# A recommendation model on eight cores: six units of the one-hot product in place of four, and 146 gathers in place of 154

## The chip, the cores and the metric

One Trainium2 chip, all eight cores. Each core works on 256 of the 2048 rows and shares nothing with the others. The time is device microseconds of the slowest core.

## The reference

For each row, 40 history positions of two tables (`emb_seq`, 12500 x 64) are looked up and joined to 128 features; the same for the item. An attention network of three layers scores each position, the scores weigh the history, and a small network of three layers makes one number of it:

```python
mask = seq_inputs[:, :, 0] != 0
seq_embed = concat([emb_seq[i][seq_inputs[:, :, i]] for i in range(2)])
item_embed = concat([emb_seq[i][item_inputs[:, i]] for i in range(2)])
info = concat([q, seq_embed, q - seq_embed, q * seq_embed])    # q: item_embed, repeated
h = sigmoid(info @ att_W1 + att_b1)                            # 512 -> 80
h = sigmoid(h @ att_W2 + att_b2)                               # 80 -> 40
att = softmax(where(mask, (h @ att_Wf + att_bf)[..., 0], NEG_INF))
user_info = einsum('bl,bld->bd', att, seq_embed)
info_all = batch_norm(concat([user_info, item_embed, dense, emb_sparse rows]))
# then prelu(@ ffn_W1), prelu(@ ffn_W2), sigmoid(@ out_W)
```

## The kernel before

A core's 256 rows are two tiles of 128. The rows of `emb_seq` come in two ways.

**Gathers.** GpSimd issues one indirect DMA for each history position, table and tile (`gather`, L406: 128 rows of 64 numbers), with a small `memset` of `idle` (L403) between two of them. There are 154: 4 for the items, 144 for the histories, 6 sparse.

**The one-hot product.** Eight positions of tile 1 (28 to 32, `GROWN`, and 20 to 24, `MIXED`) aren't gathered. Their 16 pairs of position and table form four *units* of 512 columns (4 positions x 128 rows). The tables are loaded by SyncE in 7 pieces of 7 *chunks* (`staged`, `load_piece`); a chunk is 128 pairs of table rows. ScalarE (`copy_batch`, L742 and L743) and VectorE (`split`, L881) split each piece into `high_part` and `low_part` of type float32r, in 28 batches, so that two products keep the precision. For each of 49 chunks VectorE fills a *hot matrix* (`heat`, L873) that has a one where a key falls on this chunk's row, in one of four slots (`HOTS`), and TensorE multiplies (`grow`, L440): 2 tables x 2 parts x 2 units, 8 matmuls of 512 columns, added up in one PSUM bank for each unit. At the end `pick` (L947) keeps the even or the odd row of each pair, and a matmul with `fold` brings it to 128 features.

**The steps.** The attention runs in `COUNT` = 20 steps of mostly four positions: 0 to 9 for tile 0, 10 to 19 for tile 1. In each step TensorE turns the rows (`turn`, L456, into `turned`), ScalarE copies them (`copy_step`, L693), VectorE multiplies them by the item (`product`, L952), TensorE does layer 1 (L462 and L464, into `pre1`), VectorE adds the item's part (`add_item`, L958), ScalarE does a tanh (`tanh1`, L696), TensorE layer 2 (into `pre2`), ScalarE `tanh2` (L699), TensorE the logits (L479). Each engine has its own order, written out by hand, and does it strictly in that order; semaphores join them. Seven chunks are multiplied before step 0, then three in each of steps 0 to 13 (`EARLY_CHUNKS`, `PER_STEP`, `grown_in`). TensorE's order in a step is: turn, a chunk, layer 1, a chunk, layer 2, a chunk, logits. `GROWN_STEP` is 14: there `pick` runs once all chunks are done, and step 14 also handles the grown positions beside its own. Step 15 is the mixed step: its `turn` folds picked units, and TensorE turns its rows back for the weighted sum (`turn_mixed_rows`).

**Around it.** From step 10 on the weights of tile 0 are known; ScalarE multiplies its 40 rows by them in four parts (`weigh_in_place`, L722, steps 10 to 13), VectorE adds each part (`add_quarter`, L994, steps 11 to 14) and joins them (`join_quarters`, L1000, step 14). In step 16 VectorE adds 20 weighted rows of tile 1 (`add_rows`, L1013) ahead of step 17's product. From step 16 on TensorE fills pauses with matmuls on `awake` (`keep_awake`, L598).

## Time and profile before

| | |
|---|---|
| median of 3 runs | 254.51 us (254.16 to 275.31) |
| the profiled execution | 256.85 us; span of its slowest core, core 3: 254.9 us |
| spans of the eight cores | 251.4 to 254.9 us |
| TensorE matmul busy | 212.3 us (83%), 857 instructions |
| VectorE busy | 186.9 us (73%) |
| ScalarE busy | 89.7 us (35%) |
| GpSimd busy | 213.2 us (84%) |
| mean granted clock of TensorE | 0.824 (core 0) to 0.913 (core 4) |

The page gives the busy time of each engine over the whole span, and the chain of work that ended last, followed back from the last instruction. The timeline gives instructions in order of time; the stretches give busy time and granted clock between two moments. Unless a core is named, the rows are core 3's. A busy time of TensorE holds overlapping matmuls, so the distance between two starts tells more than a duration.

### The profile page before, as it was taken

Reading aid. Unit: us, or ns where it says so; the run is one execution under the profiler, and the core shown is the slowest. Engines: PE = TensorE matmul, PEld = TensorE weight load, DVE = VectorE, ACT = ScalarE, POOL = GpSimd, SP = SyncE. Lnnn points to the kernel's source line nnn. Section 1 sums busy time; section 2 is a strip of 40 time slices with the busy share of each in tenths; the row PEclk is TensorE's granted clock in tenths of the full one; section 3 lists DMA queues with packets and bytes.
Section 4 is the critical chain, followed back from the end, with each engine's and each line's share of the span. In section 5 each row is a group of like instructions: output and inputs, shape, how many; then the busy total and the mean of one; then the engine's idle time right before and its main releaser. Section 6 shows DMA issues by size and latency. Waiting matters only on the chain.

```text
span 254.9 us, 2571 instructions; the slowest of 8 cores (251.4 to 254.9 us)
## 1 busy us (share of the span) xinstructions
PE 212.3 (83%) x857; PEld 134.7 (53%) x857; DVE 186.9 (73%) x237; ACT 89.7 (35%) x195; POOL 213.2 (84%) x311
## 2 busy tenths in 40 slices
PE   0848876999999996919999689897997897989995
PEld 0735653667757754516756456564655232624562
DVE  5497989999999996825999959486976327157662
ACT  2441240444342442302442336156617212432543
POOL 3888888888888888888888888888888888888800
PEclk9999999799999998985999978688888667566887
DMA  6961124111511511151111101111111111111200
GB/s 147 257 178 29 22 36 152 22 24 25 166 21 21 163 23 23 21 168 22 22 21 23 21 21 21 24 23 24 21 21 21 21 23 22 24 24 19 23 8 0
DMA packets 7189, 12.35 MB, mean 48 GB/s; under 512 B 2636, under 2 KB 2776, under 8 KB 7176
## 3 DMA queue, kind: packets, MB, share of 16 engines
q0 software_dynamic: 4928, 5.06, 12.5%
q1 hardware_dynamic: 2248, 7.13, 9.2%
q8 instruction: 7, 0.11, 0.2%
q14 instruction: 6, 0.05, 0.1%
HBM read 12.18 MB, written 0.00 MB: 48 GB/s over the span
## 4 chain that ended last, share of the span: by engine, by line
POOL 67%; issue 13%; PE 11%; DVE 4%; ACT 2%; DMA 2%; DVEq 0%
POOL hist L406 44%; POOL idle L403 21%; PE pre L464 2%; PE pre L462 2%; POOL items L406 2%; PE mid L479 1%; ACT hidden L696 1%; PE mid L469 1%; DMA raw<-index 1%; DMA hist<-table,idx 1%; DVE quarter_sum L994 1%; DVE pre L958 1%; PE grown L500 1%; PE turned L456 1%; PE ffn L598 1%
## 5 line engine op out<-in xcount | busy, mean ns | idle before, releaser
L406 POOL DMA_INDIRECT hist<-table,idx x144 | 136.9, 951 | 23.7 <-issue 23.7
L873 DVE TENSOR_SCALAR hot<-rel 128x2049 fp32r<-128x2049 bf16 x49 | 110.1, 2276 | 0.0
L403 POOL MEMSET idle<- 128x384 uint8 x153 | 66.6, 435 | 0.1
L440 PE MATMUL grown<-hot,high_part 128*128 128x512 f32 x98 | 51.1, 521 | 7.9 <-DVE low_part L881 3.8
L440 PE MATMUL grown<-hot,low_part 128*128 128x512 f32 x98 | 41.8, 426 | 0.0
L696 ACT ACTIVATE hidden<-pre,half_b 80x512 f32<-80x512 f32 (+1 forms) x20 | 13.2, 662 | 53.2 <-DVE pre L958 43.1
L440 PEld LDWEIGHTS grown<-hot,high_part 128*128 128x128 f32 x98 | 20.2, 206 | 22.1 <-issue 19.3
L952 DVE TENSOR_TENSOR prod_t<-turned,item_t 128x512 f32<-128x512 f32 (+1 forms) x20 | 13.2, 662 | 25.1 <-ACT hist_t L693 18.9
L693 ACT COPY hist_t<-turned 128x512 f32<-128x512 f32 (+1 forms) x20 | 11.2, 562 | 48.5 <-PE turned L456 32.2
L742 ACT COPY sums<-staged 128x448 f32<-128x448 f32 x28 | 15.0, 536 | 37.4 <-DVE low_part L881 24.6
L456 PE MATMUL turned<-packed,hist 128*128 128x128 f32 x72 | 14.0, 324 | 15.4 <-DMA hist<-table,idx 15.4
L462 PE MATMUL pre<-hist_t,w_hist 128*80 128x512 f32 (+1 forms) x40 | 25.1, 715 | 1.5 <-ACT hist_t L693 1.5
L464 PE MATMUL pre<-prod_t,packed 128*80 128x512 f32 (+1 forms) x40 | 22.7, 652 | 3.8 <-DVE prod_t L952 3.8
L958 DVE TENSOR_TENSOR pre<-pre,item_part 80x512 f32<-80x512 f32 (+1 forms) x20 | 13.3, 664 | 16.2 <-PE pre L464 15.9
L440 PEld LDWEIGHTS grown<-hot,low_part 128*128 128x128 f32 x98 | 20.3, 207 | 4.8
L440 PE MATMUL ffn<-hot,low_part 128*128 128x512 f32 x49 | 21.0, 428 | 0.0
L440 PE MATMUL spare<-hot,high_part 128*128 128x512 f32 x49 | 20.9, 426 | 0.0
L440 PE MATMUL spare<-hot,low_part 128*128 128x512 f32 x49 | 20.8, 425 | 0.0
L881 DVE TENSOR_TENSOR low_part<-sums,high_part 128x448 fp32r<-128x448 f32 x28 | 17.2, 614 | 4.9 <-ACT high_part L743 4.9
L440 PE MATMUL ffn<-hot,high_part 128*128 128x512 f32 x49 | 20.7, 422 | 0.0
L456 PEld LDWEIGHTS turned<-packed,hist 128*128 128x128 f32 x72 | 10.1, 173 | 16.8 <-DMA hist<-table,idx 16.1
L464 PEld LDWEIGHTS pre<-prod_t,packed 128*80 128x80 f32 x40 | 6.5, 172 | 19.1 <-DVE prod_t L952 9.6
(190 smaller groups left out, 256.0 us busy)
## 6 DMA issues: line engine op xcount, KB each, us to landing
staged<-table SPq DMA_DIRECT2D x7, 896.0 KB
hist<-table,idx POOLq DMA_INDIRECT x144
packed<-weights SPq DMA_DIRECT2D x1, 480.5 KB
raw<-index SPq DMA_DIRECT2D x1, 129.0 KB, 2.4
sparse_rows<-sparse_table,idx POOLq DMA_INDIRECT x6
hist<-key_index SPq DMA_DIRECT2D x1, 72.0 KB, 2.3
items<-table,idx POOLq DMA_INDIRECT x4
y<-dense_t SPq DMA_DIRECT2D x2, 1.0 KB
```

The costliest lines, as they stand in the source:

```text
L403: filler = nc.gpsimd.memset(idle[:, turn % (2 * IDLE_RUN), :], 0)
L406: gp.indirect_dma_start(rows, None, source, bass.IndirectOffsetOnAxis(ap=column, axis=0)).then_inc(landed, 16)
L440: last = nc.tensor.matmul(grown_of[u][:, 0:GROWN_COLS], rows, hot[:, c % HOTS, u * GROWN_COLS:(u + 1) * GROWN_COLS], start=(c == 0 and par ...
L456: last = nc.tensor.transpose(turned[:, j * P:(j + 1) * P], hist[:, t, (first + j) * D:(first + j + 1) * D], ident)
L462: nc.tensor.matmul(pre1[0:A1, cols], w1_hist[:, :], hist_t[:, cols], start=True, stop=False)
L464: nc.tensor.matmul(pre1[0:A1, cols], w1_prod, prod_t[:, cols], start=False, stop=True).then_inc(layer1_done, 1)
L696: return nc.scalar.activation(to, source, ACT.Tanh, scale=0.5, bias=half_b1[:, :])
L742: nc.scalar.copy(remainder, given)
L873: nc.vector.tensor_scalar(hot[:, c % HOTS, 0:REL_ROWS * REL_COLS].rearrange("p (r x) -> p r x", r=REL_ROWS), rel[:, :, 0:REL_COLS], float( ...
L881: nc.vector.tensor_tensor(low_part[k][:, n, :, :].rearrange("p c e -> p (c e)")[:, cols], remainder, high_part[k][:, n, :, :].rearrange("p ...
L952: return nc.vector.tensor_tensor(to[:, 0:size * P].rearrange("p (l b) -> p l b", b=P), source[:, 0:size * P].rearrange("p (l b) -> p l b", ...
L958: return nc.vector.tensor_tensor(columns, columns, item_part[:, t * P:(t + 1) * P].unsqueeze(1).broadcast_to([A1, size, P]), ALU.add)
```

## The change

A third group of positions, 16 to 20 of tile 1, is taken from the gathers (8 fewer: 146) and given to the product: six units, 12 matmuls for each chunk. `MIXED` has two groups; step 14 is now (16, 20), step 15 (20, 24), and both fold picked units.

Six units take six PSUM banks. So for steps 0 to 13 the one bank `turned` holds, one after another, the turned rows, layer 1, layer 2 and the logits of a step; VectorE takes the logits out (`take_logits`) before the next `turn`.

The hot matrix is made in two ways. For four units VectorE fills a bf16 matrix (`hot16`, two slots), and ScalarE casts its 2048 columns to float32r (`cast`). For the other two VectorE fills float32r directly, 1024 columns. Three casts stand in ScalarE's order in each step, ten before step 0.

In the start, all spreading of keys (`spread_odd`, `copy_odd`, the new `relate`) is done before the first product, and 8 batches in place of 6 are split before step 0. `staged` has two buffers in place of three, and `picked` lies in them. `pick` handles the mixed units first. `weigh_in_place` moves to steps 12 to 15, `add_quarter` to 13 to 16, `join_quarters` to 16, in front of `add_rows`; `copy_user(0)` moves to 17, the batch norm's square root to step 2, its VectorE part to step 9.

The diff, cut to its core:

```diff
-        self.MIXED = (20, 24)
+        self.MIXED = ((20, 24), (16, 20))
...
-    STAGED, HOTS = 3, 4
+    STAGED, HOTS, HOTS16 = 2, 4, 2
     GROWN_SIZE = s.GROWN[1] - s.GROWN[0]
     GROWN_COLS = GROWN_SIZE * P
 
-    UNIT_TABLES = (0, 1, 0, 1)
+    UNIT_TABLES = (0, 1, 0, 1, 0, 1)
     UNITS = len(UNIT_TABLES)
     KEYS = UNITS * GROWN_COLS
 
-    REL_ROWS, REL_COLS = 3, -(-KEYS // 3)
+    CAST_UNITS = 4
+    CAST_COLS = CAST_UNITS * GROWN_COLS
+    DIRECT_PITCH = GROWN_COLS + 8
+
+    REL_ROWS, REL_COLS = 3, -(-CAST_COLS // 3)
...
-    EARLY_BATCHES, BATCHES_PER_STEP = 6, 2
+    EARLY_BATCHES = 2 * NB * 2
+    BATCHES_OF_STEP = {0: 8, 1: 10, 3: 12, 4: 14, 5: 16, 6: 18, 7: 20, 8: 22, 10: 24, 11: 26}
...
+    FIRST_SUM = FIRST_1 + 2
...
+        def pre1_of(i):
+
+            return late_pre if i >= GROWN_STEP else turned
+
+        def pre2_of(i):
+
+            return mid if i >= GROWN_STEP else turned
+
+        def logits_at(i):
+            t, first, size = STEPS[i]
+            return logits[:, t, first:first + size] if i >= GROWN_STEP else turned[:, N // 2:N // 2 + size]
+
+        def picked_of(u):
+
+            flat = staged[u // 3][:, :, :, :].rearrange("p n c e -> p (n c e)")
+            return flat[:, u % 3 * GROWN_COLS:(u % 3 + 1) * GROWN_COLS]
+
+        def hot_of(slot, u):
+            first = u * GROWN_COLS if u < CAST_UNITS else CAST_COLS + (u - CAST_UNITS) * DIRECT_PITCH
+            return hot[:, slot, first:first + GROWN_COLS]
...
-                    sp.wait_ge(hot_used, (piece - STAGED + 1) * PER_PIECE)
+                    sp.wait_ge(low_part_ready, (piece - STAGED + 1) * 2 * NB)
...
-            def grow(c):
+            def grow_table(c, n):
 
                 piece, at = divmod(c, PER_PIECE)
                 k = piece % STAGED
-                if at == 0:
-                    pe.wait_ge(piece_landed[k], 16 * (piece // STAGED + 1))
-
-                pe.wait_ge(low_part_ready, 2 * NB * piece + (NB if at < PER_PIECE // 2 else 2 * NB))
-                pe.wait_ge(hot_ready, c + 1)
+                if n == 0:
+
+                    pe.wait_ge(low_part_ready, 2 * NB * piece + (NB if at < PER_PIECE // 2 else 2 * NB))
+                    pe.wait_ge(hot_cast, c + 1)
+                    pe.wait_ge(hot_ready, c + 1)
+                for part, rows in enumerate((high_part[k][:, n, at, :], low_part[k][:, n, at, :])):
+                    for u in range(n, UNITS, NB):
+                        last = nc.tensor.matmul(grown_of[u][:, 0:GROWN_COLS], rows, hot_of(c % HOTS, u),
+                                                start=(c == 0 and part == 0), stop=(c == CHUNKS - 1 and part == 1))
+                if n == NB - 1:
+                    last.then_inc(hot_used, 1)
+
+            def grow(c):
                 for n in range(NB):
-                    for part, rows in enumerate((high_part[k][:, n, at, :], low_part[k][:, n, at, :])):
-                        for u in range(n, UNITS, NB):
-                            last = nc.tensor.matmul(grown_of[u][:, 0:GROWN_COLS], rows, hot[:, c % HOTS, u * GROWN_COLS:(u + 1) * GROWN_COLS],
-                                                    start=(c == 0 and part == 0), stop=(c == CHUNKS - 1 and part == 1))
-                last.then_inc(hot_used, 1)
+                    grow_table(c, n)
...
+                if 0 < i <= GROWN_STEP:
+                    pe.wait_ge(logits_taken, i)
+                if i in MIXED_STEPS:
+
+                    pe.wait_ge(picked_ready, i - GROWN_STEP + 1)
                     for n in range(NB):
-                        last = nc.tensor.matmul(turned[n * E:(n + 1) * E, :], fold, picked[:, NB + n, :], start=True, stop=True)
+                        last = nc.tensor.matmul(turned[n * E:(n + 1) * E, :], fold, picked_of(MIXED_STEPS[i] + n), start=True, stop=True)
...
+                pre = pre1_of(i)[0:A1, cols]
                 pe.wait_ge(step_copied, i + 1)
-                nc.tensor.matmul(pre1[0:A1, cols], w1_hist[:, :], hist_t[:, cols], start=True, stop=False)
+                if i < GROWN_STEP:
+
+                    pe.wait_ge(product_ready, i + 1)
+                nc.tensor.matmul(pre, w1_hist[:, :], hist_t[:, cols], start=True, stop=False)
                 pe.wait_ge(product_ready, i + 1)
-                nc.tensor.matmul(pre1[0:A1, cols], w1_prod, prod_t[:, cols], start=False, stop=True).then_inc(layer1_done, 1)
+                nc.tensor.matmul(pre, w1_prod, prod_t[:, cols], start=False, stop=True).then_inc(layer1_done, 1)
...
-                todo = grown_in(i)
+                todo = [(c, n) for c in grown_in(i) for n in range(NB)]
                 if i <= EARLY_TURN:
                     turn(i)
-                for c in todo[0:1]:
-                    grow(c)
+                for c, n in todo[0:2]:
+                    grow_table(c, n)
...
-                for c in todo[1:2]:
-                    grow(c)
+                for c, n in todo[2:3]:
+                    grow_table(c, n)
...
-                for c in todo[2:]:
-                    grow(c)
+                for c, n in todo[3:5]:
+                    grow_table(c, n)
                 keep_awake(i, 1)
                 if i < EARLY_TURN or i == COUNT - 1:
                     logits_of(i)
+                for c, n in todo[5:]:
+                    grow_table(c, n)
...
+            def cast(c):
+
+                act.wait_ge(hot16_ready, c + 1)
+                if c >= HOTS:
+                    act.wait_ge(hot_used, c - HOTS + 1)
+                nc.scalar.copy(hot[:, c % HOTS, 0:CAST_COLS], hot16[:, c % HOTS16, 0:CAST_COLS]).then_inc(hot_cast, 1)
+
+            copy_batch(1)
+            cast(0)
+            copy_batch(2)
+            cast(1)
+            copy_batch(3)
+            cast(2)
+            cast(3)
...
+                ahead = grown_in(i + 1)
                 if first_batch is not None:
-                    copy_batch(second_batch)
+                    copy_batch(first_batch)
+                for c in ahead[0:1]:
+                    cast(c)
 
...
+                for c in ahead[2:]:
+                    cast(c)
+                if FIRST_SUM <= i < FIRST_SUM + SUM_STEPS:
+                    weigh_in_place(range((i - FIRST_SUM) * SUM_ROWS, (i - FIRST_SUM + 1) * SUM_ROWS))
+                if i == GROWN_STEP + 3:
...
+            def relate(u):
+
+                dve.wait_ge(pairs_spread, u + 1)
+                first = (u - CAST_UNITS) * GROWN_COLS
+                nc.vector.tensor_scalar(rel_direct[:, first:first + GROWN_COLS], grown_of[u][:, 0:GROWN_COLS], lane_key, None,
+                                        ALU.add).then_inc(direct_read, 1)
+
             def copy_odd(u):
 
                 dve.wait_ge(odd_spread, u + 1)
-                nc.vector.tensor_copy(key_odd[:, u * GROWN_COLS:(u + 1) * GROWN_COLS], odd_of[u][:, 0:GROWN_COLS]).then_inc(odd_copied, 1)
+                nc.vector.tensor_copy(key_odd[:, u * GROWN_COLS:(u + 1) * GROWN_COLS], grown_of[u][:, 0:GROWN_COLS]).then_inc(odd_copied, 1)
+
+            def grown_columns(flat):
+                return flat.rearrange("p (u b) -> p u b", b=GROWN_COLS)
 
             def heat(c):
 
+                if c >= HOTS16:
+                    dve.wait_ge(hot_cast, c - HOTS16 + 1)
+                nc.vector.tensor_scalar(hot16[:, c % HOTS16, 0:REL_ROWS * REL_COLS].rearrange("p (r x) -> p r x", r=REL_ROWS),
+                                        rel[:, :, 0:REL_COLS], float(c), None, ALU.is_equal).then_inc(hot16_ready, 1)
                 if c >= HOTS:
                     dve.wait_ge(hot_used, c - HOTS + 1)
-                nc.vector.tensor_scalar(hot[:, c % HOTS, 0:REL_ROWS * REL_COLS].rearrange("p (r x) -> p r x", r=REL_ROWS),
-                                        rel[:, :, 0:REL_COLS], float(c), None, ALU.is_equal).then_inc(hot_ready, 1)
+                nc.vector.tensor_scalar(hot[:, c % HOTS, CAST_COLS:].rearrange("p (u x) -> p u x", x=DIRECT_PITCH)[:, :, 0:GROWN_COLS],
+                                        grown_columns(rel_direct[:, :]), float(c), None, ALU.is_equal).then_inc(hot_ready, 1)
...
+                for n in reversed(range(0, UNITS, NB)):
+                    for u in range(n, n + NB):
+                        cols = slice(u * GROWN_COLS, (u + 1) * GROWN_COLS)
+                        last = nc.vector.scalar_tensor_tensor(picked_of(u), key_odd[:, cols], upper, grown_of[u][:, 0:GROWN_COLS],
+                                                              ALU.is_equal, ALU.mult)
+                    last.then_inc(picked_ready, 1)
...
+            def take_logits(i):
+
+                t, first, size = STEPS[i]
+                dve.wait_ge(logits_done, i + 1)
+                nc.vector.copy_predicated(logit[:, t, first:first + size], kept[:, t, first:first + size], logits_at(i)).then_inc(logits_taken, 1)
...
+                for c in ahead[0:1]:
+                    heat(c)
                 if first_batch is not None:
                     split(first_batch)
-                for c in ahead[0:-2]:
-                    heat(c)
                 if i == 0:
                     dve.wait_ge(item_part_ready, 1)
                 if i == COUNT - 1:
                     add_rows(2, 1, PART_B[0], range(PART_B[0] + 4, PART_B[0] + 6))
                 add_item(i)
+                for c in ahead[1:2]:
+                    heat(c)
                 if second_batch is not None:
                     split(second_batch)
-                for c in ahead[-2:-1]:
-                    heat(c)
-                for c in ahead[-1:]:
-                    heat(c)
+                if i < GROWN_STEP:
+                    for c in ahead[2:]:
+                        heat(c)
+                    take_logits(i)
...
-                if FIRST_1 < i <= FIRST_1 + SUM_STEPS:
-                    add_quarter(i - FIRST_1 - 1)
                 if i == GROWN_STEP:
-                    join_quarters()
                     dve.wait_ge(sum_step, 1)
                     diagonal(0)
+                if FIRST_SUM < i <= FIRST_SUM + SUM_STEPS:
+                    add_quarter(i - FIRST_SUM - 1)
+                if i == FIRST_SUM + SUM_STEPS:
+                    join_quarters()
```

## Rows read from the trace of the kernel before

**Rows 1.** The page: shares of the chain of work that ended last, by engine.
```profile
POOL 67%; issue 13%; PE 11%; DVE 4%; ACT 2%; DMA 2%; DVEq 0%
```

**Rows 2.** The page's groups: count | busy us, mean ns | idle before, releaser.
```profile
L873 DVE TENSOR_SCALAR hot<-rel 128x2049 fp32r<-128x2049 bf16 x49 | 110.1, 2276 | 0.0
...
L952 DVE TENSOR_TENSOR prod_t<-turned,item_t 128x512 f32<-128x512 f32 (+1 forms) x20 | 13.2, 662 | 25.1 <-ACT hist_t L693 18.9
```

**Rows 3.** Timeline of core 3's TensorE, one step (start us, us, line, operation).
```profile
59.98 0.64 PE L456 MATMUL turned<-packed,hist 128*128 128x128 f32 x4
...
60.68 0.40 PE L440 MATMUL ffn<-hot,high_part 128*128 128x512 f32 x1
...
62.10 0.39 PE L440 MATMUL spare<-hot,low_part 128*128 128x512 f32 x1
...
68.99 0.64 PE L456 MATMUL turned<-packed,hist 128*128 128x128 f32 x4
```

**Rows 4.** The same timeline on core 0, one step.
```profile
62.90 0.73 PE L456 MATMUL turned<-packed,hist 128*128 128x128 f32 x4
...
63.72 0.43 PE L440 MATMUL ffn<-hot,high_part 128*128 128x512 f32 x1
...
65.30 0.43 PE L440 MATMUL spare<-hot,low_part 128*128 128x512 f32 x1
...
73.20 0.73 PE L456 MATMUL turned<-packed,hist 128*128 128x128 f32 x4
```

**Rows 5.** Stretches, cores 0, 3, 7: PE, PEld, DVE, ACT, POOL, clock, DMA.
```profile
50.00:70.00 20.00, 20.00 (x79) 13.99 (x80) 17.96 (x15) 7.24 (x15) 17.85 (x27) 0.81 0.22 59
...
50.00:70.00 20.00, 19.98 (x95) 13.95 (x94) 19.52 (x15) 7.54 (x15) 17.85 (x27) 1.00 0.29 68
...
120.00:140.00 20.00, 20.00 (x80) 13.90 (x79) 17.31 (x14) 7.40 (x14) 17.85 (x27) 0.81 0.12 23
```

**Rows 6.** Timeline of GpSimd: gather 1 and gather 113 of the histories.
```profile
10.62 0.95 POOL L406 DMA_INDIRECT hist<-table,idx  x1 [0.16 <-issue]
...
184.06 0.95 POOL L406 DMA_INDIRECT hist<-table,idx  x1 [0.17 <-issue]
```

**Rows 7.** Timeline of VectorE and ScalarE in the start.
```profile
13.63 2.28 DVE L873 TENSOR_SCALAR hot<-rel 128x2049 fp32r<-128x2049 bf16 x1
...
36.48 0.54 ACT L742 COPY sums<-staged 128x448 f32<-128x448 f32 x1 [0.69 <-issue]
...
37.42 0.58 ACT L693 COPY hist_t<-turned 128x512 f32<-128x512 f32 x1
```

**Rows 8.** Groups of ScalarE by line and shape: count | busy us, mean ns.
```profile
L696 ACT ACTIVATE hidden<-pre,half_b 80x512 f32<-80x512 f32 x18 | 12.3, 684 | 52.7 <-DVE pre L958 43.1 <-issue 9.6
L722 ACT ACTIVATE hist<-hist,weight 128x128 f32<-128x128 f32 x40 | 12.1, 389 | 0.0
...
L696 ACT ACTIVATE hidden<-pre,half_b 80x256 f32<-80x256 f32 x2 | 0.9, 470 | 0.5 <-issue 0.5
```

**Rows 9.** Timeline of the first microseconds: VectorE's indices, GpSimd's first gather.
```profile
3.69 0.24 DVE L843 TENSOR_SCALAR wrap<-raw 128x166 f32<-128x166 int32 x1
...
4.05 1.19 POOL L406 DMA_INDIRECT items<-table,idx  x1 [3.60 <-DVE idx L847]
```

**Rows 10.** Timeline from the last product on, steps 14 to 17.
```profile
195.05 0.43 PE L440 MATMUL spare<-hot,low_part 128*128 128x512 f32 x1
...
197.31 0.75 PE L456 MATMUL turned<-packed,hist 128*128 128x128 f32 x4 [1.42 <-DMA hist<-table,idx]
...
209.99 2.35 DVE L994 TENSOR_REDUCE quarter_sum<-hist 128x128 f32<-128x1280 f32 x1
...
213.50 0.68 DVE L952 TENSOR_TENSOR prod_t<-turned,item_t 128x512 f32<-128x512 f32 x1
...
227.32 4.74 DVE L1013 SCALAR_TENSOR_TENSOR sums<-hist,weight,sums 128x128 f32<-128x128 f32 x18
...
231.97 0.68 DVE L952 TENSOR_TENSOR prod_t<-turned,item_t 128x512 f32<-128x512 f32 x1
```

164 lines of the change are left out of this document (84 added, 80 removed).

## The prediction

> **What bounds the kernel now.** I read the chain that ended last first. Two thirds of it is GpSimd, gather after gather [rows 1], so one is tempted to price the change as eight gathers fewer. That chain leaves GpSimd at step 14, though: the gathers of step 14 land and `turn(14)` starts at 197.31 us, and from there to 254.9 the chain is TensorE, VectorE and ScalarE handing the steps on to each other [rows 10]. So two numbers make the time: when step 14 can start, and how long the rest takes.
>
> The gathers run at (184.06 - 10.62) / 112 = 1.549 us each [rows 6], 12.39 us for a step of eight. `turn(i)` of a step can't come before its gathers, so GpSimd's period is 12.39 us. The other engines' period is seen where they lag behind the gathers. On core 3, with a granted clock of 1.00, `turn` comes at 59.98 and again at 68.99: 9.01 us [rows 3, 5]. On core 0, where the clock granted over that stretch is 0.81 of full (full is the 2.4 GHz level; 0.81 is a mean between the two levels), it comes at 62.90 and 73.20: 10.30 us, with TensorE busy all 20.00 of 20 us [rows 4, 5]. Both are below 12.39, so these engines catch up, then wait for gathers. TensorE's margin is 2 to 3.4 us a step.
>
> **The change, part by part.**
>
> *Products.* Each of 49 chunks now takes 12 matmuls of 512 columns in place of 8. One costs (62.10 - 60.68) / 6 = 0.237 us at full clock [rows 3] and (65.30 - 63.72) / 6 = 0.263 us at 0.81 [rows 4]. A step holds 3 chunks, so 12 more matmuls: 9.01 + 12 x 0.237 = 11.85 us at full clock, 10.30 + 12 x 0.263 = 13.46 us at 0.81. Nothing hides them: TensorE is already full in these steps. The margin over 12.39 is gone in one case and nearly gone in the other, and a late start is never caught up.
>
> *Order within a step.* `turned` now also holds pre1, pre2 and the step's logits, so `layer1` waits for the product and `turn(i + 1)` for `take_logits(i)`. The first is hidden behind chunk c0 (12 matmuls, 2.8 us, against the copy's 0.58 and the product's 0.66 [rows 2, 7]); the second behind the last half chunk, 6 matmuls, 1.4 us, against a VectorE operation of about 0.2. Between layer 1 and layer 2 stand 6 matmuls in place of 8, 1.4 to 1.6 us, against `add_item`, tanh 0.68 [rows 8] and hand-offs, some 1.6: I add 0.1. Periods: 11.95 and 13.56 us.
>
> *Hot matrices.* A 2049-column fill with float32r output takes 2.28 us now [rows 2]. The bf16 fill is bounded above by that. A tensor_scalar of 166 columns took 0.24 us [rows 9], about half a cycle a column, which for 2048 columns gives 1.2 us with its fixed part; I take 1.2. The direct part (1024 columns) lies between 0.65 (same rate) and 1.2 (half of 2.28); I take 0.7. VectorE then has 3 x 1.9 + 2 x 0.6 + 2 x 0.7 = 8.3 us a step, below either period; at the upper ends it has 3 x 3.5 + 2.6 = 13.1, below 13.56 still. The Trainium skill (VectorE: DVE Perf Modes, The perf-mode tier table) puts a 2048-element bf16 tensor_scalar in SBUF at 693 ns. With that instead of 1.2 the step would stay as it is, TensorE being the longer, and only the start would gain some 1 us.
>
> *Casts.* New on ScalarE, 2048 columns each. Tanh rows of 256 and 512 columns give (684 - 470) / 256 = 0.836 ns a column [rows 8]; 0.684 + 1536 x 0.00084 = 1.97, less some for plain copies: 1.88 us (1.8 to 2.0). Three a step, 5.6 us, with copies and activations 9.3 us, below 12: hidden in the steps. Not hidden in the start.
>
> *The start.* Before, `heat(0)` begins at 13.63 and `copy_step(0)` at 37.42 [rows 7]. Now VectorE does two `relate` and six `copy_odd` (0.6 to 0.7 each) ahead of `heat(0)`: some 4.2 us later, 17.8; fill and cast put the first product at 21. ScalarE's queue then holds seven batch copies (a pair costs 37.42 - 36.48 = 0.94 to 1.03 [rows 7], 7.2 us), ten casts (18.8) and the two item copies (0.75) in front of `copy_step(0)`: 26.7 us from 13.2. To this come its waits: 4.8 for `heat(0)`, 5.5 for the items turned and multiplied behind products 0 to 3, 3.9 for VectorE's subtractions between the batches. `copy_step(0)` starts at 54.2, 17 us later than before. Product, layer 1 (2.1 at 0.81), `add_item`, tanh: layer 2 of step 0 at 59.4 (59.0 at full clock).
>
> *End of the products.* Thirteen periods later comes layer 2 of step 13, then 18 matmuls, layer 2 and the logits: 5.65 us at 0.81, 4.95 at full clock. The square root's two table loads, now in step 2, and `weigh_in_place` in step 12 hold `copy_step` back by more than its cover, 0.5 us at the long period, 1.5 at the short one. At 0.81: 59.4 + 176.3 + 5.65 + 0.5 = 241.8. At full clock: 59.0 + 155.4 + 4.95 + 1.5 = 220.8. Before, the last product starts at 195.05 and has its 0.26: 195.3 [rows 10].
>
> *The rest.* Before: 254.9 - 195.3 = 59.6 us. It is not shortened by fewer gathers, as no step after 14 waits for one. Changed in it: a quarter sum and then two picks ahead of the fold of step 14, and four more transposes before `grown_fold` where 2 us of landing stood: +2.0. Step 14 loses the join (213.50 - 209.99 - 2.35 = 1.2 with the diagonal [rows 10]): -1.0. `weigh_in_place` (ten of forty that took 12.1 us [rows 8]: 3.0) now stands in step 15 before the grown units' tanh, whose logits TensorE needs before `turn(16)`: +3.0. A quarter sum of 2.35 and the join move into step 16, ahead of `add_rows`, which already ran up to `product(17)` (227.32 + 4.74 against 231.97 [rows 10]): +3.4. Sum +7.4: 67.0 us.
>
> *Sum.* 241.8 + 67.0 = 308.8 us of span. This profiled execution took 256.85 us for a span of 254.9, 1.95 outside it, and lies 2.3 above the median of 254.51. In terms of that median: 308.8 + 1.95 - 2.34 = 308.4. At full clock 220.8 + 67.0 gives 287.4.
>
> **Which clock.** The time is that of the slowest core. Core 0 has 0.81 all through 50 to 70 us, and core 7 has it over 120 to 140 with TensorE busy 20.00 of 20 us [rows 5]. With half as many products again there is more such work on every core, so I expect at least one core at 0.81 for nearly the whole product stage.
>
> **The rivals.**
> - *TensorE sets the period, one core at 0.81 throughout* (forecast, 0.60): 308 us.
> - *The same with full clock on every core* (0.22): 287 us. Core 3 had 1.00 while it was as busy, which speaks for it; cores 0 and 7 speak against it [rows 5]. Mixtures lie between.
> - *The direct fill blocks GpSimd* (0.08). GpSimd's first gather took 1.19 us beside VectorE's small tensor_scalars, against 0.95 later [rows 6, 9]. If each of 49 fills cost GpSimd 0.7 us, step 13 would land at 185 + 34 = 219, after the 207 of the full-clock case but before the 231 of the other. It decides only above 1 us a fill; at 1.5 us, landing 259, end 259 + 11 + 67 = 337 us. Below nothing it can't cost: a gather has no more to gain than its 0.95. The Trainium skill (SBUF — State Buffer, Who interferes with whom) says that a VectorE operation in a two-port mode and a GpSimd operation exclude each other for a whole instruction. By that rule with the lower price it would be hidden here at 0.81 and worth some 7 us more at full clock.
> - *The start and the tail hide more than I count* (0.05), both at full clock: ScalarE's queue 5 us shorter, half of the 7.4: 278 us.
> - *Gathers still set the end* (0.05, the other side): eight fewer give 8 x 1.549 = 12.4 us, 242 us. It needs a TensorE period well under 9 us, so that steps wait for gathers again and step 13 is done soon after its landing at 185. Twelve matmuls at 0.237 speak against it; even with no stall, 49 x 12 x 0.237 = 139 us of products, 14 x 3.3 us for the rest of the steps (9.01 - 24 x 0.237) and a start some 3 us behind `heat(0)`'s old 13.63 end at 202, after 195.3.
>
> **How the numbers follow.** Predicted 308 us. The range takes in the full-clock case and, above, a 0.4 us longer period with slower casts: 285 to 321 us, about 0.85 of the chance. A difference of 2% is about what a measurement of this kernel can tell. Slower holds the first four cases: 0.95. Of the last, 0.03 is a gain that the later start and tail mostly eat (same) and 0.02 is faster.
>
> **What would show it.** `copy_step(0)` near 54 us; `turn` to `turn` near 13.5 us on a core at 0.81 and 12 at full clock; `turn` no longer waiting for a DMA in steps 1 to 13; the last product at 221 to 242; 67 us behind it; GpSimd done near 230 and off the chain; matmuls still 0.237 or 0.263 apart. The prediction fails if the period is under 11 us, or if the last product ends before 205.

## The result, and the profile after

The changed kernel takes 286.94 us (median of 4 runs, 286.51 to 287.17) against 255.04 us before (4 runs): ratio 1.126, 95% interval 1.122 to 1.131, slower by 31.9 us. One of the four runs before fell in a slow state and took 275.31 us; the ratio leaves such runs out, and against the median of the other three, 254.51, the difference is 32.4 us. The profiled execution took 286.51 us for a span of 284.6 on core 6.

The page of the kernel after (the group rows have the columns of [rows 2]):

```profile
span 284.6 us, 3197 instructions; the slowest of 8 cores (282.9 to 284.6 us)
...
PE 244.7 (86%) x1079; PEld 163.8 (58%) x1081; DVE 179.0 (63%) x305; ACT 178.1 (63%) x245; POOL 220.9 (78%) x295
...
PEclk9999979979999999999999999999999989688697
...
PE 62%; DVE 17%; ACT 14%; DMA 3%; issue 3%; SPq 0%; ACTq 0%; DVEq 0%
...
L436 POOL DMA_INDIRECT hist<-table,idx x136 | 136.2, 1002 | 22.3 <-issue 22.3
L806 ACT CAST hot<-hot 128x2048 fp32r<-128x2048 bf16 x49 | 92.8, 1899 | 23.0 <-DVE hot L952 22.9
L433 POOL MEMSET idle<- 128x384 uint8 x145 | 75.1, 518 | 0.1
L952 DVE TENSOR_SCALAR hot<-rel 128x2049 bf16<-128x2049 bf16 x49 | 59.5, 1213 | 5.8 <-ACT hot L806 5.8
...
L956 DVE TENSOR_SCALAR hot<-rel_direct 128x1024 fp32r<-128x1024 bf16 x49 | 40.2, 821 | 0.6 <-PE mid L469 0.6
```

Against [rows 1] the chain has left GpSimd altogether: no share of it is POOL. VectorE and ScalarE now have the same load, 178 to 179 us each, since ScalarE took 92.8 us of casts. A gather and its pause cost more than before (1002 and 518 ns against 951 and 435).

The timeline of TensorE on core 6, the first steps and the last (start us, us):

```profile
22.00 0.77 PE L469 MATMUL grown<-hot,high_part 128*128 128x512 f32 x1 [5.23 <-ACT hot L806]
...
38.05 0.47 PE L469 MATMUL grown<-hot,high_part 128*128 128x512 f32 x1 [2.30 <-issue]
...
51.48 0.47 PE L469 MATMUL grown<-hot,high_part 128*128 128x512 f32 x1 [2.79 <-ACT hot L806]
...
56.55 1.96 PE L502 MATMUL turned<-hist_t,w_hist 128*80 128x512 f32 x2 [2.05 <-DVE prod_t L1036]
...
67.00 0.60 PE L492 MATMUL turned<-packed,hist 128*128 128x128 f32 x4
...
210.74 0.60 PE L492 MATMUL turned<-packed,hist 128*128 128x128 f32 x4
...
222.64 0.40 PE L469 MATMUL mid<-hot,low_part 128*128 128x512 f32 x1
```

`turn(1)` comes at 67.00 and `turn(13)` at 210.74: 143.74 / 12 = 11.98 us a step (11.92 to 11.96 in eleven of the twelve, 12.42 where ScalarE's two table loads stand), and none of these turns waits for a gather. Core 6 is the latest of the eight here: on the others `turn(1)` comes at 65.41 to 66.67. Three holes stand in the start, of 2.30, 2.79 and 2.05 us. Behind the last product, which ends at 222.9, come 61.7 us.

The stretches of core 0 in the kernel after (columns as in [rows 5]):

```profile
130.00:170.00 40.00, 39.57 (x173) 27.17 (x172) 26.27 (x37) 28.92 (x31) 36.19 (x47) 1.00 0.18 42
...
225.00:284.60 59.60, 42.63 (x185) 20.09 (x183) 33.08 (x84) 24.04 (x62) 21.66 (x31) 0.84 0.07 10
```

TensorE is 99% busy in the product stage with a granted clock of 1.00, the 2.4 GHz level. So are the other seven cores in these 40 us.

### The profile page after: what moved, and what is told of

The parts are those of the page before. It is cut to its first block, busy times and chain, and to the rows that moved or that the text cites. A ratio compares the mean times of both kernels' runs of the same rounds, so it can differ in the third digit from the quotient of the medians.

```text
span 284.6 us, 3197 instructions; the slowest of 8 cores (282.9 to 284.6 us)
## 1 busy us (share of the span) xinstructions
PE 244.7 (86%) x1079; PEld 163.8 (58%) x1081; DVE 179.0 (63%) x305; ACT 178.1 (63%) x245; POOL 220.9 (78%) x295
## 4 chain that ended last, share of the span: by engine, by line
PE 62%; DVE 17%; ACT 14%; DMA 3%; issue 3%; SPq 0%; ACTq 0%; DVEq 0%
PE grown L469 13%; PE spare L469 7%; PE mid L469 7%; PE late_pre L469 5%; PE ffn L469 5%; ACT hot L806 4%; PE turned L502 4%; PE turned L504 4%; ACT hidden L739 4%; DVE turned L1042 3%; DMA staged<-table 3%; PE turned L509 3%; DVE hot L952 2%; DVE quarter_sum L1089 2%; PE turned L492 2%
## 5 line engine op out<-in xcount | busy, mean ns | idle before, releaser
L436 POOL DMA_INDIRECT hist<-table,idx x136 | 136.2, 1002 | 22.3 <-issue 22.3
L806 ACT CAST hot<-hot 128x2048 fp32r<-128x2048 bf16 x49 | 92.8, 1899 | 23.0 <-DVE hot L952 22.9
L433 POOL MEMSET idle<- 128x384 uint8 x145 | 75.1, 518 | 0.1
L952 DVE TENSOR_SCALAR hot<-rel 128x2049 bf16<-128x2049 bf16 x49 | 59.5, 1213 | 5.8 <-ACT hot L806 5.8
L956 DVE TENSOR_SCALAR hot<-rel_direct 128x1024 fp32r<-128x1024 bf16 x49 | 40.2, 821 | 0.6 <-PE mid L469 0.6
L469 PE MATMUL grown<-hot,low_part 128*128 128x512 f32 x98 | 39.2, 400 | 0.0
L964 DVE TENSOR_TENSOR low_part<-sums,high_part 128x448 fp32r<-128x448 f32 x28 | 17.3, 619 | 10.6 <-ACT high_part L788 10.4
L469 PE MATMUL late_pre<-hot,low_part 128*128 128x512 f32 x49 | 19.8, 404 | 0.0
L469 PE MATMUL mid<-hot,high_part 128*128 128x512 f32 x49 | 19.7, 401 | 0.0
L469 PE MATMUL late_pre<-hot,high_part 128*128 128x512 f32 x49 | 19.6, 401 | 0.0
L469 PE MATMUL mid<-hot,low_part 128*128 128x512 f32 x49 | 19.6, 399 | 0.0
L739 ACT ACTIVATE hidden<-turned,half_b 80x512 f32<-80x512 f32 x14 | 9.6, 683 | 14.3 <-DVE turned L1042 14.3
```

The source lines that it names most:

```text
L433: filler = nc.gpsimd.memset(idle[:, turn % (2 * IDLE_RUN), :], 0)
L436: gp.indirect_dma_start(rows, None, source, bass.IndirectOffsetOnAxis(ap=column, axis=0)).then_inc(landed, 16)
L469: last = nc.tensor.matmul(grown_of[u][:, 0:GROWN_COLS], rows, hot_of(c % HOTS, u), start=(c == 0 and part == 0), stop=(c == CHUNKS - 1 and ...
L739: return nc.scalar.activation(to, source, ACT.Tanh, scale=0.5, bias=half_b1[:, :])
L806: nc.scalar.copy(hot[:, c % HOTS, 0:CAST_COLS], hot16[:, c % HOTS16, 0:CAST_COLS]).then_inc(hot_cast, 1)
L952: nc.vector.tensor_scalar(hot16[:, c % HOTS16, 0:REL_ROWS * REL_COLS].rearrange("p (r x) -> p r x", r=REL_ROWS), rel[:, :, 0:REL_COLS], fl ...
```

## The experiments

### The kernel before again, and its products alone

> The kernel before, unchanged, to see its granted clocks a second time. If the 0.81 of cores 0 and 1 belongs to the way this kernel loads TensorE (busy, but with pauses of some us once the gathers are caught up), 0.81 stretches come again on several cores, on whichever chip, and the mean clock of the cores is again 0.82 to 0.91. If it belonged to that one execution or chip, the product steps show 1.00 on all cores and means above 0.93. Time 254 to 256 us either way.

Measured: 255.09 us, ratio 1.002 (0.999 to 1.005). Its core 0, the same stretches as in [rows 5]:

```profile
50.00:70.00 20.00, 19.99 (x95) 13.96 (x94) 19.49 (x15) 7.52 (x15) 17.85 (x27) 1.00 0.28 68
120.00:140.00 20.00, 17.02 (x73) 11.62 (x72) 16.48 (x13) 6.85 (x14) 17.85 (x27) 0.92 0.13 23
```

Core 0 does the same work at 1.00 where it had 0.81 in [rows 5]. In the second stretch TensorE waits for gathers and is busy 17.02 of 20 us. So the kernel does not always bring the 0.81 with it. It wasn't a single case either: of 43 executions of this kernel whose clocks are on record, two more have means as low, 256.61 us with 0.812 to 0.858 on cores 4 to 7, and 256.12 us with 0.832 to 0.885 on cores 0 to 3, against 0.897 and more on every core of the other 40. Both took 1 to 2 us more than the median of their series, 255.06. What brings it is not shown. The chain of this run is 84% GpSimd and ends so (start us, us):

```profile
240.41 0.95 POOL sparse_rows L406
241.97 3.33 DMA sparse_rows<-sparse_table,idx
```

GpSimd's gathers hold it from the start to the landing of the last sparse rows, at 245.3 us. [Rows 10] had shown a chain that leaves GpSimd at step 14. The two chains lie close together in the kernel before.

```diff
-                        for u in range(n, UNITS, NB):
+                        for turn_no, u in enumerate((n, n + NB, n)):
...
```

The `start` and `stop` conditions of the matmul are changed to fit and are left out here.

> The kernel before with one part of the change alone: 12 matmuls of 512 columns for each chunk in place of 8 (unit 0 and unit 1 multiplied a second time, so the eight grown and mixed positions come out wrong). Theory, TensorE's matmuls set the period: turn to turn goes from 9.0 to 11.95 us at clock 1.00 (13.5 at 0.81), the start is some 3 us later, the last product ends near 211 us, the time is about 270 us (293 with a core at 0.81). Rival, the casts or the single bank of the changed kernel set its period and not the matmuls: turn to turn stays near 9 to 10, gathers hide it, and the time stays under 260 us.

Measured: 261.51 us, ratio 1.026 (1.021 to 1.031), below what was expected. Timeline of TensorE on its core 2:

```profile
54.04 0.63 PE L456 MATMUL turned<-packed,hist 128*128 128x128 f32 x4
...
194.82 0.64 PE L456 MATMUL turned<-packed,hist 128*128 128x128 f32 x4
...
206.58 0.40 PE L440 MATMUL grown<-hot,low_part 128*128 128x512 f32 x1
```

Twelve steps take 140.78 us, 11.73 each, and the last product starts at 206.58 instead of 194.72 in the run above, 11.9 us later; but the span, 257.6 us, is only 5.4 longer. Behind the last product stand 50.8 us instead of 57.2. Its chain has no share of GpSimd. In the kernel before, TensorE reached the end early and then waited for the last gathers; 6.5 of the 11.9 us went into that wait. This profiled execution, 259.62 us, was the fastest of the four; by the ratio the kernel is some 6.6 us slower than the one before.

### Does a busier TensorE shorten the end?

Another reading of those 50.8 us was the clock: TensorE never pauses in that kernel's product stage, and has 0.96 behind the products (core 2) instead of 0.89 (core 6 of the kernel before again). So I filled the pauses of the kernel before, and nothing else:

```diff
+                if 6 <= i <= GROWN_STEP:
+                    for _ in range(12):
+                        nc.tensor.matmul(pre1[:, 0:GROWN_COLS], awake[:, 0:P], awake[:, :], start=True, stop=True)
                 if i <= EARLY_TURN:
                     turn(i)
```

> The kernel before with one thing added: 12 matmuls on the table of zeros that keep_awake uses, with 342 columns each, into a free bank ahead of the turn of steps 6 to 14, the steps in which TensorE waits for the gathers. They produce nothing that is read. Theory (the granted clock of the tail depends on whether TensorE had been paused in the product stage: kernel with 12 matmuls a chunk had a tail of 50.8 us, the kernel before 57 to 60): the clock of steps 6 to 14 is at 1.00 without the stretches at 0.50 to 0.83, the last product stays at 195 to 197 us, since the fillers fit into the wait, and the tail takes 51 to 54 us: 248 to 251 us in all, ratio about 0.975. Rival (the tail's clock has nothing to do with pauses before it, or the fillers push the turns): 255 to 258 us.

Measured: 255.34 us, ratio 0.998 (0.994 to 1.001): no gain. Stretches of its core 3:

```profile
98.00:193.00 95.00, 91.86 (x410) 56.57 (x409) 72.25 (x65) 35.28 (x81) 84.92 (x124) 1.00 0.13 31
193.00:253.00 60.00, 46.68 (x202) 22.61 (x200) 29.57 (x83) 21.04 (x50) 43.94 (x64) 0.85 0.11 19
```

The clock went to 1.00 up to the last product (193.2 us), but the rest has 0.85 and takes 60 us, and the chain is 82% GpSimd with the sparse rows near its end. My theory of the clock is wrong for this place: a TensorE that is 97% busy up to the last product did not carry its clock into the end, and the end waited for gathers as before. As the clock of the end didn't rise, this run does not say what a faster end would give. That gathers are why the kernel before has the longer end rests on its chain, which they hold up to 245.3 of 252.2 us, and on its absence with twelve matmuls.

### The products of two units left out

```diff
-                    for u in range(n, UNITS, NB):
+                    for u in range(n, CAST_UNITS, NB):
```

> The changed kernel without the products of units 4 and 5 (positions 16 to 20 of tile 1 come out wrong): 8 matmuls for each chunk, everything else kept: casts, one bank, six picks, late start, new tail. Theory, matmuls set the period: turn to turn falls from 11.94 to 9.2 to 10 us until the gathers (here 1.6 to 1.7 us each) are caught up near step 10 to 12; then step 13 waits for its landing near 200, the last product ends near 211 us in place of 223 and the time is about 275 us. Rival, ScalarE's order or the hand-offs through the one bank set it: turn to turn stays at 11 to 12 us and the time at 284 to 287 us.

Measured: 280.29 us, ratio 1.099 (1.094 to 1.103): only 6.7 us below the kernel after, and some 5 above what I expected. TensorE's timeline on core 1, its slowest:

```profile
162.99 1.09 PE L492 MATMUL turned<-packed,hist 128*128 128x128 f32 x4 [4.00 <-DMA hist<-table,idx]
176.42 0.63 PE L492 MATMUL turned<-packed,hist 128*128 128x128 f32 x4 [0.25 <-DMA hist<-table,idx]
189.91 1.08 PE L492 MATMUL turned<-packed,hist 128*128 128x128 f32 x4 [2.76 <-DMA hist<-table,idx]
203.74 1.09 PE L492 MATMUL turned<-packed,hist 128*128 128x128 f32 x4 [2.48 <-DMA hist<-table,idx]
```

Up to step 9 a step takes 9.9 to 10.4 us (12.8 at the table loads); then `turn` waits for gathers again, and from step 9 on the distance is 13.4 to 14.1 us. The kernel before had 12.39. GpSimd had become slower, and it holds most of the chain:

```profile
L436 POOL DMA_INDIRECT hist<-table,idx x136 | 140.6, 1034 | 22.4 <-issue 22.4
L433 POOL MEMSET idle<- 128x384 uint8 x145 | 70.4, 486 | 0.1
...
POOL 64%; PE 15%; issue 9%; DVE 6%; ACT 4%; DMA 2%; DVEq 0%
```

### What slows the gathers

The new direct fill has a float32r output like the fill of before (2276 ns for 2049 columns [rows 2]), but takes 680 ns for 1024 where it is fastest (on the mean 821), well under half. It reads one run and writes rows of 512. I wrote it as 1025 columns in five rows of 205 (the core of the edit; the layout of `rel_direct` and the columns that the products read follow it):

```diff
-                nc.vector.tensor_scalar(hot[:, c % HOTS, CAST_COLS:].rearrange("p (u x) -> p u x", x=DIRECT_PITCH)[:, :, 0:GROWN_COLS],
-                                        grown_columns(rel_direct[:, :]), float(c), None, ALU.is_equal).then_inc(hot_ready, 1)
+                nc.vector.tensor_scalar(hot[:, c % HOTS, CAST_COLS:CAST_COLS + 1025].rearrange("p (r x) -> p r x", r=5),
+                                        rel_direct[:, :, 0:205], float(c), None, ALU.is_equal).then_inc(hot_ready, 1)
...
```

> The kernel after, with VectorE's direct fill of units 4 and 5 written as one run of 1025 columns in 5 rows of 205 instead of two rows of 512 (rel_direct is laid out the same way and written in pieces). Question: do GpSimd's gathers slow from 1.549 us (before: 951 ns and the 435 ns memset) to about 1.68 us (after: 1002 and 518 ns) because of the form in which this fill runs? Theory (the fill runs four columns a cycle and takes the memory port that VectorE shares with GpSimd): the fill goes from 821 ns to about 1210 ns, since odd rows run two columns a cycle like the 1213 ns cast fill, and in turn the gather returns to about 951 ns and the memset to about 435 ns. VectorE has room (63% busy), the gathers do not end before the turns in the kernel after, so the time stays at 287 +- 1.5 us, with the start 0.5 to 1 us later. Rival (all VectorE traffic slows the gathers, whatever its form): fill 1210 ns and gathers still at 1002 and 518 ns. Rival (the gathers matter to the time): faster by 3 us or more.

> The same fill form on the kernel in which the products of units 4 and 5 are left out (their columns of the grown table, positions 16 to 20 of tile 1, are not computed; everything else is). There the turns waited for the gathers from step 9 on, at 13.4 to 14.1 us a step, and it took 280.3 us. Theory (the fill's form slows the gathers): the gathers return to 12.4 us a step, the last product moves from 216 to 205 to 208 us, and the time is 270 to 274 us. Rival (the gathers are slow for another reason, such as the traffic of the DMA queues or of VectorE in any form): still 13.4 to 14 us a step from step 9 on and about 280 us.

Measured: 288.25 us with all six units, ratio 1.126 (1.119 to 1.132), no change; 271.94 us with four units' products, ratio 1.063 (1.057 to 1.069), 8.4 us faster than the same kernel with the faster fill. The groups of the latter, columns as in [rows 2]:

```profile
L436 POOL DMA_INDIRECT hist<-table,idx x136 | 129.3, 951 | 22.4 <-issue 22.4
...
L433 POOL MEMSET idle<- 128x384 uint8 x145 | 63.1, 435 | 0.1
...
L961 DVE TENSOR_SCALAR hot<-rel_direct 128x1025 fp32r<-128x1025 bf16 x49 | 59.2, 1208 | 0.0
...
DVE 36%; PE 26%; ACT 24%; issue 9%; DMA 3%; SPq 0%; ACTq 0%; DVEq 0%
```

The fill takes 1208 ns instead of 763, and gather and pause are back at 951 and 435 ns, in both kernels. (The rate in the first expectation, four columns a cycle for the fast form, was wrong: taken as one rate, (1213 - 680) / (2049 - 1024) = 0.52 ns a column is that of the bf16 fill too, which the same expectation puts at two, and half the (2276 - 1208) / (2049 - 1025) = 1.04 ns of a float32r fill in the other form.) So the form of one VectorE instruction costs GpSimd 136 x 0.051 + 145 x 0.083 = 19 us in the kernel after, 0.39 us for each of 49 fills. The Trainium skill (SBUF — State Buffer, Who interferes with whom) tells of an exclusive lock on the ports that VectorE shares with GpSimd, held by a VectorE instruction in a two-port mode. The traces agree in the direction and in the recovery; they do not show in which mode a fill ran. The fast fill is held up at times as well: it takes 676 to 1227 ns in the kernel after, the slow one only 1199 to 1215. Where TensorE sets the pace the 19 us are hidden; where gathers do they are not: the last product moves from 215.98 to 207.25, and GpSimd, with 64% of the chain in the kernel with the faster fill, has no share of it.

### How far the gathers are from the path in the kernel after

```diff
-    PAUSE, IDLE_RUN = 384, 16
+    PAUSE, IDLE_RUN = 480, 12
```

> The kernel after with GpSimd's pause between gathers written over 480 columns instead of 384 (a run of 12 buffers instead of 16, for space), so that a gather with its pause takes about 0.11 us more, which is some 16 us over the 146 gathers: about what the gathers that the change removed would cost. Theory (TensorE sets the pace and the gathers have a margin that shrinks from step to step; with 8 matmuls a chunk the same gathers let turn(13) go at 203.7 us, against 210.7 here, so there are 7 us left): no turn waits before step 10 or so, turn(13) is 5 to 6 us later because 115 gathers ahead of it cost 12.7 us, time 290 to 293 us. Rival (the gathers have no margin and set the pace after all): 299 to 303 us. Rival (they are far off the path): 286 to 288 us.

Measured: 290.46 us, ratio 1.143 (1.140 to 1.146), 3.5 us above the kernel after. Gather and pause are 1012 and 588 ns, 0.080 us more together, 9.2 us over the 115 gathers. Two turns wait, those of steps 12 and 13:

```profile
198.61 0.63 PE L492 MATMUL turned<-packed,hist 128*128 128x128 f32 x4 [0.86 <-DMA hist<-table,idx]
...
212.94 1.02 PE L492 MATMUL turned<-packed,hist 128*128 128x128 f32 x4 [2.21 <-DMA hist<-table,idx]
```

The gather that step 13 waits for last, the 112th of the histories, starts 10.45 us later than in the kernel after (core 6 there, core 7 here):

```profile
200.04 0.95 POOL L436 DMA_INDIRECT hist<-table,idx  x1 [0.17 <-issue]
...
210.49 0.95 POOL L436 DMA_INDIRECT hist<-table,idx  x1 [0.17 <-issue]
```

That is more than 9.2, since the mean of 0.080 us also holds gathers behind the fills, which lose less. This kernel's `turn(1)` was at 65.76, so without waits `turn(13)` would have come at 65.76 + 143.74 = 209.5; it came 3.4 us later, for 10.45 us of slower gathers. The margin at step 13 is thus some 7 us, and some 8 for a `turn(1)` at 67.00.

The eight gathers that the change took away are another matter, as they are those of step 14 and stood behind all of step 13's. An estimate from the rows: put back behind the 112th, at 1.55 us each, they would land by some 216, ahead of the last product at 222.9, and move the start of the last sparse gather from 247.64 to 260, with 25 us left to the end of the span. By it they would be hidden altogether, and the change bought nothing with them. No run tried it.

### The start

Two experiments ask what makes `turn(1)` late. The first makes fewer chunks ahead of step 0: two casts and fills go behind `copy_step(0)` and `product(0)`, and so do two of the eight batches that are split early, which the expectation doesn't name (the core of the edit is shown).

```diff
-    EARLY_BATCHES = 2 * NB * 2
...
+    EARLY_BATCHES = 6
...
-            for c in range(EARLY_CHUNKS, EARLY_CHUNKS + PER_STEP):
-                cast(c)
+            cast(EARLY_CHUNKS)
...
```

> The kernel after, with fewer chunks of the hot table made ahead of the first step: the casts and fills of two of the three chunks that follow the six early ones come behind copy_step(0) and product(0) instead of ahead of them, and layer 1 of step 0 takes what remains. Theory (the step pace is set by TensorE at 11.95 us, so that every us by which the second turn starts sooner comes off the end): copy_step(0) at about 49 us instead of 55.0, layer 2 of step 0 at 55 to 56 instead of 61.7, second turn at about 61 instead of 67.0, last product some 6 us sooner (216.5), time about 281 us. Rival (the start is made up later, or the gathers then set the pace because the steps run ahead of them): the last product stays at 222 and the time at 286 to 288 us.

Measured: 289.67 us, ratio 1.132 (1.125 to 1.139): not faster. On core 3 `copy_step(0)` did come at 48.52 instead of 54.84, yet the second turn at 66.75 instead of 65.67. TensorE's timeline on core 3:

```profile
55.93 0.65 PE L509 MATMUL turned<-hidden,packed 80*64 80x256 f32 x4 [1.22 <-ACT hidden L739]
63.17 1.01 PE L519 MATMUL turned<-half_wf,hidden 128*128 128x2 f32 x4 [3.20 <-ACT hidden L742]
66.75 1.05 PE L492 MATMUL turned<-packed,hist 128*128 128x128 f32 x4
```

The moved casts stand in ScalarE's queue ahead of `tanh2`, and TensorE waits 3.20 us for it. The work had changed its place in the queue and kept its size. Step 1 then takes 13.43 us, and the last product comes 3.2 us later (224.53 against 221.34).

The second leaves every chunk where it is and takes away waits. In the kernel after ScalarE stands still twice behind TensorE, with casts queued behind:

```profile
32.58 0.37 ACT L816 COPY item_t<-turned 128x256 f32<-128x256 f32 x1 [3.43 <-PE turned L628]
35.79 0.37 ACT L818 COPY item_part<-turned 80x256 f32<-80x256 f32 x1 [2.84 <-PE turned L632]
```

```diff
             cast(3)
+            cast(4)
+            cast(5)
             act.wait_ge(items_turned, 1)
             nc.scalar.copy(item_t[:, :], early[:, 0:ROWS]).then_inc(items_copied, 1)
+            cast(6)
             act.wait_ge(item_part_done, 1)
             nc.scalar.copy(item_part[:, :], early[0:A1, ROWS:2 * ROWS]).then_inc(item_part_ready, 1)
-            for c in range(4, EARLY_CHUNKS):
-                cast(c)
```

> The kernel after, with only the order of ScalarE's queue at the start changed: the casts of chunks 4 and 5 come ahead of the copy of item_t, and the cast of chunk 6 ahead of the copy of item_part. In the kernel after ScalarE stood idle for 3.43 us until the items were turned and 2.84 us until item_part was done, with casts queued behind, and TensorE then waited 2.30 us and 2.79 us for casts. Theory (the start is set by the chain VectorE fill, ScalarE cast and the in-order waits in it): chunk 6 is cast by 35.5 us instead of 41.5, turn(0) at about 43.6 us instead of 48.1, copy_step(0) at about 49.5 instead of 55.0, the second turn at 61 to 62 instead of 67.0, the last product 5 us sooner (about 217.5) and the time about 282 us. Rival (another chain, such as the sums of the staged rows or TensorE's own work, sets the start): the idle time on ScalarE only moves, the second turn stays at 66 to 67 and the time at 286 to 288 us.

Measured: 281.10 us, ratio 1.106 (1.103 to 1.109), 5 us faster than the kernel after by the ratios, for a changed order of three casts. On cores 6 and 7 of its profiled execution the first cast came 1.4 and 4.3 us later than on core 3; core 3, with a span of 278.1 us, is shown (ScalarE, then TensorE):

```profile
25.28 7.43 ACT L806 CAST hot<-hot 128x2048 fp32r<-128x2048 bf16 x4
32.70 0.37 ACT L818 COPY item_t<-turned 128x256 f32<-128x256 f32 x1
32.97 1.91 ACT L806 CAST hot<-hot 128x2048 fp32r<-128x2048 bf16 x1
35.91 0.37 ACT L821 COPY item_part<-turned 80x256 f32<-80x256 f32 x1 [1.03 <-PE turned L632]
...
49.93 0.58 ACT L736 COPY hist_t<-turned 128x512 f32<-128x512 f32 x1
...
60.33 0.60 PE L492 MATMUL turned<-packed,hist 128*128 128x128 f32 x4
...
215.98 0.40 PE L469 MATMUL mid<-hot,low_part 128*128 128x512 f32 x1
```

On core 3 of the kernel after these three were at 54.84, 65.67 and 221.34: `copy_step(0)` is 4.9 us earlier, the second turn 5.3, the last product 5.4. Waits in an engine's queue at the start, and not its work, were worth this much.

> Three orders changed together in the kernel after: ScalarE's casts ahead of the item copies (as in the kernel with that alone), two of the three chunks made ahead of step 0 moved behind copy_step(0) and product(0), and the first sum of units one step pair sooner (FIRST_SUM = FIRST_1), which alone was worth 2 us. The moved chunks alone brought copy_step(0) 6.5 us forward and the last product not at all. Theory (with ScalarE free at the start, the chunks moved behind step 0 are ready in time): second turn at 57 to 60 us instead of 67.0, last product at 213 to 216, plus some 2.5 for the sums in steps 11 and 12, time 277 to 280 us. Rival (TensorE's products and the casts before the second turn need their time in any order): second turn at 61 to 62 as with the casts alone, time 280 to 282 us. Second rival: nothing of it reaches the end, 284 to 286.

Measured: 282.66 us, ratio 1.112 (1.109 to 1.115): between what the two rivals gave, and no better than the casts alone. The moved chunks again cost TensorE 3.20 us at `tanh2` and the second turn comes at 62.10; steps 1 and 3 take 13.5 and 12.9 us. The early sums (below) leave 58.1 us behind the last product in place of 61.7, and cost 3.2 us in steps 11 and 12. As three orders changed together, what each is worth here is not shown.

### The weighted sums

```diff
-    FIRST_SUM = FIRST_1 + 2
+    FIRST_SUM = FIRST_1
```

> The changed kernel with the weighing and the quarter sums of tile 0 back in steps 10 to 13 and 11 to 14, and the join in step 14. Theory: TensorE's 2.6 us for the grown units' tanh in step 15 go, VectorE's product of step 17 comes some 3 us earlier, the join costs 1 us in step 14; ScalarE has 12.3 us of work in steps 10 and 11 against a period of 11.9, which costs 1 us. Together 3 to 5 us faster than the changed kernel, 282 to 284 us. Rival, the moved work was hidden in the tail anyway: no change, 287 us.

Measured: 284.89 us, ratio 1.117 (1.113 to 1.122), 2 us faster than the kernel after and not 3 to 5. Steps 11 and 12 take 14.41 and 12.66 us, which is 3.2 more and not 1; the last product is 2.7 us later, and 57.3 us follow it in place of 61.7. In the kernel after the two places that this changes are these (TensorE, core 6):

```profile
247.03 1.01 PE L519 MATMUL mid<-half_wf,grown_hidden 128*128 128x2 f32 x4 [2.60 <-ACT grown_hidden L742]
247.91 1.09 PE L492 MATMUL turned<-packed,hist 128*128 128x128 f32 x4
...
262.10 1.99 PE L504 MATMUL late_pre<-prod_t,packed 128*80 128x512 f32 x2 [3.97 <-DVE prod_t L1036]
```

The first wait is for the tanh that stands behind `weigh_in_place`, the second for the product behind a quarter sum, the join and `add_rows`. The change moved both there.

## Why the prediction was right or wrong, point by point

**Where the 31.9 us are**, by spans, from the run of the kernel before again (252.2) over the one with twelve matmuls (257.6) to the kernel after (284.6):

| | us |
|---|---|
| twelve matmuls in a chunk, less the wait for the last gathers | +5.4 |
| `turn(1)` at 67.00 in place of 54.04 | +13.0 |
| steps 1 to 13 at 11.98 in place of 11.73, and the rest of step 13 | +3.1 |
| last product to end, 61.7 in place of 50.8 | +10.9 |

That is 32.4 us of span, each taken from one profiled execution. The first row is 6.6 us by the ratio of that kernel's runs, so single rows are good to about 1 us.

**Direction and mechanism.** Right: TensorE's chain sets the pace, the gathers have left it, and a late start is not caught up.

**"Which clock" failed.** The forecast of 308 us, 21 above the measured time, took one core at 0.81 through the product stage, because core 0 and core 7 had it in [rows 5] with TensorE fully busy. No core has it here, with 39.57 of 40 us busy at 1.00, and the kernel before shows clocks as low in three of 43 executions. It was a property of a few executions, and I read it as one of the work. The case named as full clock, with a chance of 0.22 and 287.4 us, is the one that came, at 286.9; the range held because it took this case in. That the two agree to 0.5 us is luck in part: the spans are 287.8 and 284.6, from 2.1 us too few up to the last product and 5.3 too many behind it, and the 2.3 us that the sum took off for the slower profiled execution brings it close.

**Period.** 11.95 us predicted at full clock; 11.92 to 11.96 measured. Two small errors cancel: twelve matmuls alone gave 11.64 to 11.72 and not 11.85, and the rest of the change added some 0.26 and not 0.1. The second wait at `turn` was hidden, as argued; half of the 0.26 is idle time of TensorE (0.43 us in the 40 of core 0 above, against none with twelve matmuls alone), which fits the 0.1 added for the way from layer 1 over `add_item` and tanh to layer 2; the rest stays open.

**Fills and casts.** Predicted 1.2, 0.7 and 1.88 us. Measured 1.213, 0.68 at the least and 0.821 on the mean, and 1.899. The Trainium skill (VectorE: DVE Perf Modes, The perf-mode tier table) has 693 ns for 2048 bf16 columns; the 2049 columns in three rows took 1213, the rate that [rows 9] had given.

**Start.** `heat(0)` predicted at 17.8, measured 18.60; first product 21 and 22.00; `copy_step(0)` 54.2 and 55.03. Layer 2 of step 0 was predicted at 59.0 and starts at 61.68. TensorE has nothing to do for 2.05 us until the copy and the product are done, and layer 1 then takes until 60.1, at a granted clock of 0.55 over 56.5 to 60.2 us, between the 1.2 and the 2.4 GHz level; 2.1 us had been counted for it. The end of the products comes at 222.9 instead of 220.8, 2.1 us late, mostly from this. The waits in ScalarE's queue, 14.2 us, I had counted but not questioned; 5 us of them could be had by order alone.

**The end.** Predicted 67.0, measured 61.7, and two errors cancel in part. The base of 59.6 us held waits that a later TensorE no longer has: without them it is 50.8. (It was 57.2 in the second execution; the other 2.4 may be the clock of the end, 0.70 in the first and 0.89 in the second.) "It is not shortened by fewer gathers, as no step after 14 waits for one" was thus the wrong step: the kernel before waits for its last ones in other executions. On top of it came 10.9 us, not 7.4: the part up to `turn(16)` +5.5 instead of +4.0, and `turn(17)` to `turn(18)` 9.71 instead of 4.90, +4.8 instead of +3.4. How much of this is the clock, 0.84 in this part against 0.96 with twelve matmuls, no run separates.

**The direct fill against GpSimd.** A rival with 0.08: that fills slow GpSimd is real, at 0.39 us a fill and not the 0.7 assumed, and it did not decide, as the prediction had it for anything below 1 us. (For 0.7 its own numbers, 219 against 207, give 12 us at full clock and not 7.) GpSimd's last gather starts at 247.64, not near 230 as I wrote.

**Gathers still set the end**, the rival on the other side (242 us), did not happen. Even with eight matmuls a chunk and undisturbed gathers the design takes 271.9 us: there `turn(1)` is at 64.31 and 62.8 us follow the last product, so the start and the end alone outweigh what eight gathers could save.

**What stays open.** The kernel before with only the eight gathers left out was not tried; it would tell the most that the change could have given. The best version found, 281.1 us, is still 10.6% above the kernel before. Its `turn(1)`, at 60.33, is still 6.3 us behind that of the kernel with twelve matmuls; how much of this is VectorE's six `copy_odd` and how much the two-stage fill was not tried.

## What to carry to other kernels

Taking work off the bounding engine pays only up to the margin of the next one: here 2 to 3.4 us a step were free, 2.8 were added, and the start and the end had no margin at all. Before pricing a change to a queue, list what stands queued behind each wait in it, since moving three casts ahead of two waits gave 5 us, and moving two of ten early casts behind step 0 gave nothing. Read a clock or a tail from more than one execution before building on it.

## What was not expected of the hardware

Eight cores held 1.00 with TensorE 99% busy for more than 100 us, while a less busy kernel had means of 0.81 to 0.89 on some cores in three of 43 executions. And rows of 512 columns let the float32r fill take 680 ns at the least where rows of 205 take 1208, at a price of 19 us to GpSimd: the slower form of one VectorE instruction made a kernel that waits for gathers, the one with two units' products left out, 8.4 us faster.
